# A second PSUM bank for the up product, one bank for the f, x and y transposes, and earlier conditioner steps

## The chip, the cores and the metric

The kernel runs on one core of a Trainium2 chip. The metric is the device time of one execution in microseconds (us); the median of several runs counts. The engines named below are PE (TensorE, matrix products and transposes), DVE (VectorE), ACT (ScalarE), POOL (GpSimd) and SP, which issues the DMAs.

## The reference, cut to what matters

Two layers are added to `x` (4 batches of 512 tokens by 512 channels). Each starts with a "conditioner", a recurrence along the tokens in both directions with a sigmoid gate, and goes on with a feed-forward part:

```python
x = x + _L0_ffn_ref(_L0_cond_ref(x, f, f, w0, u0, cond), gate_w, up_w, down_w)
x = x + _L1_ffn_ref(_L1_cond_ref(x, f, f, w1, u1, cond), router_w, Wa, Wb)

# conditioner of (r, k, v) = (x, f, f):
ek, ekv = exp(min(k, 30)), exp(min(k, 30)) * v
nf, df = forward scans a = a * decay + ekv, b = b * decay + ek; nb, db = the same backward
base = sigmoid(r) * (nf + nb - ekv + euk * v) / max(df + db - ek + euk, 1e-8)

# feed-forward of layer 0, every operand quantised in blocks of 32 to fp8 and back:
h = silu(q(y) @ q(gate_w).T) * (q(y) @ q(up_w).T)
out = q(h) @ q(down_w).T
```

Layer 1 has a router and eight experts instead; the change does not touch its work.

## The kernel before

The feed-forward part of layer 0 is one loop over 128 **units** of 128 rows by 512 columns: 48 blocks of the three weights ("w"), 16 tiles of the conditioner's result ("y": batch, tile of 128 tokens) and 64 blocks of the product h ("h": batch b, quarter q of the 2048 inner columns, token tile i). Each engine runs its own program through the same loop variable `u`, one **step** per unit, and the engines meet through semaphores only. So the order on each engine is fixed by hand, and a wait blocks all that stands behind it on that engine.

Every unit is quantised in the same way. DVE takes block maxima (L995) and scales (L1003, L1008), POOL divides (L528, `normalise`), ACT makes a rounding constant (L672) and two steps later DVE rounds (L971 `round_up`, L977 `round_off`), POOL multiplies back (L534, `dequantise`), ACT and POOL split the result in two f16 halves (L665 `high`, L539 `rest`), and a DMA transposes it.

An h unit is made so: PE multiplies the gate product into the bank `ps_gate` and the up product into the bank `ps_up` (12 matmuls each, L1207), ACT applies silu to the gate bank (L680, into one of two `silu` buffers), and DVE multiplies that with the up bank (L984, `product`) at the head of its step, right after `round_up`. In step u PE computes the gate and the up product of the next unit and between them the down product (`ps_o`, L1207) of an earlier one. The gate product waits for the previous silu, the up product for the previous DVE product, since each has one bank.

The conditioner is spread over the same steps. It works on **chunks** (j, c): j counts batches and c the four groups of 128 channels. `conditioner_steps` says in which step each chunk's stages run: the transpose of f on PE ("f") and of x ("x"), ACT's copy of f out of PSUM into the one buffer `fT` ("ft", L616, followed by two Exp, L624 and L625), ACT's tanh of x ("th", L620), three groups of scans and sums on DVE with help by POOL ("a1", "a2", "a3"), ACT's reciprocal by Ln and Exp ("ln", L629 to L633) and DVE's quotient ("b", L939 to L954). The row of numbers named `after` holds the lag of each stage behind the chunk's first step; for j = 2, 3 and 4, which run beside the h units of batches 1 to 3, chunks follow each other every four steps. ACT may overwrite `fT` only when the previous chunk's stage a3, which ends with `num` (L918), has read it. The chunks of j = 4 are layer 1's first.

All transposes on PE (w, f, x, y units) take two PSUM banks in turn, `ps_t` and `ps_m` (`turn`, `bank_free`). With `ps_gate`, `ps_up` and the four of `ps_o` all eight banks are in use. ACT's functions sit in tables: silu, tanh, and the pair Exp and Ln. A load of a table is an instruction of its own, put in by the compiler ahead of a function whose table is not there, or written by hand (L808).

In ACT's program a step runs in this order: rounding constant, `high`, ft, th, silu, the copy of a y tile ("y_source", L687), table load, ln, the two Exp.

Of the kernel before, what the change touches and what calls it, by code (L numbers as in the profile page):

```python
# [67 lines left out]
def conditioner_steps(begins):  # L68

    starts = [(0, 2, 4, 6), [begins[0] + 1 + 11 * c for c in range(4)]]  # L70
    starts += [[begins[b] - 8 + 4 * c for c in range(4)] for b in range(1, 4)]
    after = [(0, 1, 1, 2, 1, 1, 2, 2, 3), (0, 1, 1, 2, 3, 4, 5, 12, 13)] + [(0, 1, 1, 2, 2, 3, 4, 4, 5)] * 3
    plan = {stage: {} for stage in STAGES}
    for j, chunks in enumerate(starts):
        for c, step in enumerate(chunks):
            for stage, lag in zip(STAGES, after[j]):
                if j == 1 and c == 3 and lag == 12:
                    lag = 6
                plan[stage][step + lag] = (j, c)
    return plan  # L80


def product_steps(units, homes, begins):

    gates, ups, downs, sums = {}, {}, {}, {}
    for n, u in enumerate(homes):
        if n == 0:
            gates[u - 2], ups[u - 1] = n, n
        else:
            before = homes[n - 1]  # L90
            wide = u - before >= 4
            gates[before + 1 if wide else before], ups[before + 2 if wide else u - 1] = n, n
        wide = n < 12
        down = u + (7 if wide else 4)
        while down in downs:
            down += 1
        downs[down] = n
    return gates, ups, downs


def adaln_ffn(nc, x, f, cond, w0, u0, gate_w, up_w, down_w, w1, u1, router_w, moe_a, moe_b, out):
    NB, T, C = x.shape
# [30 lines left out]

    def transposed():

        order = []
        for u in range(NU + HALF):
            if HALF <= u and UNITS[u - HALF][0] == "w":
                order.append(UNITS[u - HALF])
            if u in COND["f"]:  # L140
                order.append(("f",) + COND["f"][u])
            if u in COND["x"]:
                order.append(("x",) + COND["x"][u])
            if u + 1 < NU and UNITS[u + 1][0] == "y":
                order.append(UNITS[u + 1])
        return order
    TURNED = transposed()
    TURN_OF = {task: k for k, task in enumerate(TURNED)}
    W_OF = {unit[1:]: n for n, unit in enumerate(unit for unit in UNITS if unit[0] == "w")}
    T_OF = {unit: n for n, unit in enumerate(unit for unit in UNITS if unit[0] != "w")}  # L150

# [10 lines left out]
    with ctx:  # L162
# [138 lines left out]
        s_up = sem("s_up")  # L301
# [69 lines left out]
        def constant_of(u):  # L371

            return ps_o[2 + u % 2][:, :]

        def turn(task):

            return ps_turn[TURN_OF[task] % 2]

        block = ctx.enter_context(nc.Block())

# [466 lines left out]
        def _(dve):  # L847
# [132 lines left out]
            def product(u, unit):  # L980
                g = N_OF[unit]
                dve.wait_ge(s_silu, g + 1)
                dve.wait_ge(s_up, g + 1)
                v.scalar_tensor_tensor(out=src[:, u % 4, :], in0=ps_up[:, :], scalar=-(2.0 ** (KH - KY - KW)),  # L984
                                       in1=silu[:, g % 2, :], op0=ALU.mult, op1=ALU.mult).then_inc(s_h, 1)

            def largest(u, unit, loads):
# [211 lines left out]
        def _(pe):  # L1199
# [17 lines left out]
            def consumed(task):  # L1217

                if task[0] == "w":
                    pe.wait_ge(s_tw_lo, W_OF[task[1:]] + 1)  # L1220
                elif task[0] == "y":
                    pe.wait_ge(s_ysrc, 4 * task[1] + task[2] + 1)
                elif task[0] == "f":
                    pe.wait_ge(s_fT, task[1] * KC + task[2] + 1)
                else:
                    pe.wait_ge(s_th, task[1] * KC + task[2] + 1)

            def bank_free(task):
                if TURN_OF[task] >= 2:
                    consumed(TURNED[TURN_OF[task] - 2])  # L1230

            def cond_f(j, c, bank_=None):
                if c == 0:
# [22 lines left out]
            def product(what, g):  # L1256

                b, q, i = STEPS[g]
                w, bank_, read, done = (wg, ps_gate, s_silu, s_gate) if what == "gate" else (wu, ps_up, s_h, s_up)
                if g:  # L1260
                    pe.wait_ge(read, g)
                if b == 0 and i == 0:
                    pe.wait_ge(s_tw_lo, W_OF[0 if what == "gate" else 1, q, 3] + 1)
                if q == 0 and what == "gate":
                    landed(("y", b, i))
                split_product(bank_[:, :], lambda a, k: yT[:, a, k, P * i:P * i + P],
                              lambda c, k: w[:, q, c, k, :], KC, True, True, done)
# [31 lines left out]
            def logits(b):  # L1299

                pe.wait_ge(s_rwl, 16)
                if isinstance(b, int) and b == 0:
                    pe.wait_ge(s_ce, (NB + 1) * KC * NCE)
                else:
                    pe.wait_ge(s_y1, b)
                pe.wait_ge(s_th, (b + (NB + 1)) * KC)
                for k in range(KC):
                    t.matmul(ps_m[0:NE + 1, :], rw[:, k, :], y_ch[:, k, :], start=k == 0, stop=False)
# [153 lines left out]
```

## Time and profile before

| | us |
|---|---|
| median of 3 runs | 1119.47 |
| lowest and highest | 1115.63 and 1120.36 |
| the profiled execution | 1115.99 |
| its span, first to last instruction | 1114.3 |

Over the span PE is busy 77%, DVE 77%, ACT 50% and POOL 52%. A share of busy time mixes stages: up to about 110 us the inputs come in, until about 340 us the weights are quantised beside batch 0, until about 765 us the h units of batches 1 to 3 run, and the experts of layer 1 fill the rest. In the rows of a timeline, a number in brackets at the end is the time that the engine stood idle before this row and, behind the arrow, what it waited for.

### The profile page before, as it was taken

To read this page: it belongs to the slowest core of one execution; us is meant where nothing else is said; L and a number is where in the kernel's file an instruction comes from. 1 tells how busy PE (TensorE), PEld (TensorE's weight loads), DVE (VectorE), ACT (ScalarE), POOL (GpSimd) and SP (SyncE) were. 2 spreads that over 40 slices of the span, in tenths; PEclk is the share of its full clock that TensorE was granted. 3 is DMA by queue.
4 is the path that set the end of the run, shared out by engine and by line. 5 is a ranking of instruction groups with operands and counts; after the bars stand their busy time and mean duration, and the time that the engine had idled before them with its cause. 6 is when DMAs were issued, how large, how long until landed. Compare 5 with 4: busy or idle time off the path is not lost.

```text
span 1114.3 us, 11470 instructions
## 1 busy us (share of the span) xinstructions
PE 862.8 (77%) x3768; PEld 388.2 (35%) x3768; DVE 860.3 (77%) x1268; ACT 555.1 (50%) x851; POOL 582.0 (52%) x453
## 2 busy tenths in 40 slices
PE   1213677767788999989999889998576976976997
PEld 1111333323343444434444444443232332332332
DVE  5788688899889989689895989856479499489421
ACT  5645646467566564555644666523343443443421
POOL 4344677667666766667665676646033233233211
PEclk9999978889798999999999999999787997988999
DMA  5011412213131234222215122153502021020021
GB/s 180 29 66 39 104 48 67 66 48 77 57 104 29 64 88 123 48 57 57 57 48 142 48 58 57 29 114 89 184 1 76 1 76 76 0 76 1 0 76 38
DMA packets 113692, 72.34 MB, mean 65 GB/s; under 512 B 88928, under 2 KB 93024, under 8 KB 112608
## 3 DMA queue, kind: packets, MB, share of 16 engines
q1 hardware_dynamic: 113632, 71.61, 23.0%
q8 instruction: 30, 0.49, 0.2%
q14 instruction: 30, 0.25, 0.1%
HBM read 42.23 MB, written 8.39 MB: 45 GB/s over the span
## 4 chain that ended last, share of the span: by engine, by line
PE 32%; DVE 30%; issue 15%; POOL 12%; ACT 9%; DMA 1%; SPq 0%; DVEq 0%; POOLq 0%; ACTq 0%
PE ps_gate L1207 9%; PE ps_up L1207 8%; PE ps_o L1207 6%; POOL qp L528 4%; POOL qp L534 4%; PE ps_o L1353 3%; POOL split L539 3%; DVE fwd_n L895 2%; DVE fwd_d L884 2%; DVE ekv L913 2%; DVE amax L995 2%; DVE y_two L947 2%; DVE scale L1003 2%; DVE src L984 2%; DVE qp L971 1%
## 5 line engine op out<-in xcount | busy, mean ns | idle before, releaser
L534 POOL TENSOR_TENSOR qp<-qp,scale 128x512 f32<-128x512 f32 x128 | 136.4, 1066 | 229.1 <-DVE qp L977 228.6
L1207 PE MATMUL ps_gate<-wg,yT 128*128 128x512 f16 x768 | 190.8, 402 | 12.7 <-ACT silu L680 12.7
L528 POOL TENSOR_TENSOR qp<-src,rinv 128x512 f32<-128x512 f32 x128 | 167.9, 1312 | 49.1 <-DVE rinv L1008 49.1
L1207 PE MATMUL ps_o<-wd,hx 128*128 128x512 f16 x768 | 181.6, 388 | 7.4 <-DMA hx<-split 7.3
L1207 PE MATMUL ps_up<-wu,yT 128*128 128x512 f16 x768 | 179.6, 384 | 5.0 <-DVE src L984 4.6
L665 ACT ACTIVATE split<-qp 128x512 f16<-128x512 f32 x80 | 50.4, 630 | 201.5 <-POOL qp L534 201.5
L539 POOL TENSOR_TENSOR split<-qp,split 128x512 f16<-128x512 f32 x80 | 122.1, 1526 | 13.1 <-ACT split L665 13.0
L1207 PEld LDWEIGHTS ps_gate<-wg,yT 128*128 128x128 f16 x768 | 78.2, 103 | 110.6 <-issue 19.4
L1207 PEld LDWEIGHTS ps_o<-wd,hx 128*128 128x128 f16 x768 | 76.1, 100 | 99.7 <-DMA hx<-split 8.6
L1207 PEld LDWEIGHTS ps_up<-wu,yT 128*128 128x128 f16 x768 | 75.6, 99 | 96.0 <-DVE src L984 6.6
L995 DVE TENSOR_REDUCE amax<-src 128x16 f32<-128x512 f32 x128 | 86.4, 675 | 23.1 <-ACT src L687 23.1
L971 DVE SCALAR_TENSOR_TENSOR qp<-ps_o,qp 128x512 f32<-128x512 f32 x128 | 85.2, 666 | 18.2 <-ACT ps_o L672 17.9
L556 POOL TENSOR_TENSOR wd<-qp,wd 128x512 f16<-128x512 f32 x32 | 42.4, 1325 | 108.8 <-ACT wd L739 108.8
L1353 PE MATMUL ps_o<-wu,wd 128*128 128x512 f16 x384 | 88.0, 380 | 2.0 <-ACT fT L712 2.0
L977 DVE SCALAR_TENSOR_TENSOR qp<-ps_o,qp 128x512 f32<-128x512 f32 x128 | 87.0, 680 | 0.1
L984 DVE SCALAR_TENSOR_TENSOR src<-ps_up,silu 128x512 f32<-128x512 f32 x64 | 43.7, 683 | 50.9 <-PE ps_up L1207 43.7
L546 POOL TENSOR_TENSOR ekv<-wg,wu 128x512 f32<-128x512 f32 x12 | 20.9, 1742 | 117.2 <-DVE wg L931 117.2
L1207 PE MATMUL ps_gate<-yT,wg 128*128 128x512 f16 x192 | 57.6, 463 | 31.1 <-DVE qp L1096 28.4
L672 ACT ACTIVATE ps_o<-qp 128x512 f32<-128x512 f32 x128 | 76.1, 595 | 6.9 <-POOL qp L528 6.1
L1207 PE MATMUL ps_up<-yT,wg 128*128 128x512 f16 x192 | 58.2, 467 | 13.3 <-DVE qp L1096 13.3
L1285 PE MATMUL ps_t<-ident,qp 128*128 128x128 f32 x104 | 22.6, 356 | 49.5 <-POOL qp L534 49.3
L913 DVE TENSOR_TENSOR_SCAN ekv<-dec,ini,fwd_n 128x512 f32<-128x512 f32 x32 | 57.1, 1785 | 0.0
(186 smaller groups left out, 1432.8 us busy)
## 6 DMA issues: line engine op xcount, KB each, us to landing
f_nat<-in_fside_BxSxS_dram SPq DMA_DIRECT2D x8, 1024.0 KB, 5.6
src<-in_L_ffn_gate_w_dram SPq DMA_DIRECT2D x16, 256.0 KB, 2.6
x_nat<-in_x_dram SPq DMA_DIRECT2D x4, 1024.0 KB, 8.1
x_res<-in_x_dram SPq DMA_DIRECT2D x16, 256.0 KB, 2.6
src<-in_L_ffn_up_w_dram SPq DMA_DIRECT2D x16, 256.0 KB, 2.6
src<-in_L_ffn_down_w_dram SPq DMA_DIRECT2D x16, 256.0 KB, 3.1
x_dram<-x_res SPq DMA_DIRECT2D x16, 256.0 KB, 2.6
x_nat<-x_dram SPq DMA_DIRECT2D x4, 1024.0 KB, 7.5
```

Of the source, the lines that this page charges most:

```text
L528: nc.gpsimd.tensor_tensor(blocks(qp[:, u % 4, :]), blocks(src[:, u % 4, :]), spread(rinv[:, u % 4, :]), ALU.mult).then_inc(s_qp, 1)
L534: nc.gpsimd.tensor_tensor(at, at, spread(scale[:, u % 4, :]), ALU.mult).then_inc(s_deq, 1)
L539: nc.gpsimd.tensor_tensor(split[:, n % 3, 1, :], qp[:, u % 4, :], split[:, n % 3, 0, :], ALU.subtract).then_inc(s_lo, 1)
L665: nc.scalar.activation(split[:, n % 3, 0, :], qp[:, u % 4, :], ACT.Copy).then_inc(s_hi, 1)
L672: nc.scalar.activation(constant_of(u), qp[:, u % 4, :], ACT.Abs, scale=1.0 / DOWN20 - 1.0).then_inc(s_rc, 1)
L913: v.tensor_tensor_scan(ekv[:, ::-1], dd, fwd_n[:, ::-1], ini[:, 0:1], ALU.mult, ALU.add).then_inc(s_cd, 1)
L971: v.scalar_tensor_tensor(out=q, in0=constant_of(u), scalar=LEAST, in1=q, op0=ALU.max, op1=ALU.add).then_inc(s_qt, 1)
L977: v.scalar_tensor_tensor(out=q, in0=constant_of(u), scalar=LEAST, in1=q, op0=ALU.max, op1=ALU.subtract).then_inc(s_nq, 1)
L984: v.scalar_tensor_tensor(out=src[:, u % 4, :], in0=ps_up[:, :], scalar=-(2.0 ** (KH - KY - KW)), in1=silu[:, g % 2, :], op0=ALU.mult, op1= ...
L995: v.tensor_reduce(amax[:, u % 2, :], blocks(src[:, u % 4, :]), AX.X, ALU.max, apply_absolute_value=True).then_inc(s_amax, 1)
L1207: ins = t.matmul(bank_, lhs(a, k), rhs(c, k), start=first and k == 0 and n == 0, stop=last and k == nk - 1 and n == 2)
L1353: ins = t.matmul(ps_o[i][:, :], mT[:, a, e % 4, P * i:P * i + P], wb[:, c, e, :], start=e == 0 and n == 0, stop=e == NE - 1 and n == 2)
```

## The change

There are four edits. The up product of the h units from number 17 on (numbers count h units; 16 to 63 are batches 1 to 3) takes `ps_m` for odd numbers and `ps_up` for even ones, and waits for the DVE product of the unit two before instead of one before. From the step of up product 17 on, all transposes use `ps_t` alone, so each waits until the one before has been copied out. The lags of j = 2, 3 and 4 put f, x, ft and th into the same step (0, 0, 0, 0 instead of 0, 1, 1, 2). For j = 1, a3 moves to the step of a2 (lag 4 instead of 5). The edit in `product_steps` gives the same numbers as before, and `logits` gets a wait for the last DVE product, since it writes `ps_m`.

```diff
--- before.py
+++ after.py
@@ -69,7 +69,7 @@
 
     starts = [(0, 2, 4, 6), [begins[0] + 1 + 11 * c for c in range(4)]]
     starts += [[begins[b] - 8 + 4 * c for c in range(4)] for b in range(1, 4)]
-    after = [(0, 1, 1, 2, 1, 1, 2, 2, 3), (0, 1, 1, 2, 3, 4, 5, 12, 13)] + [(0, 1, 1, 2, 2, 3, 4, 4, 5)] * 3
+    after = [(0, 1, 1, 2, 1, 1, 2, 2, 3), (0, 1, 1, 2, 3, 4, 4, 12, 13)] + [(0, 0, 0, 0, 2, 3, 4, 4, 5)] * 3
     plan = {stage: {} for stage in STAGES}
     for j, chunks in enumerate(starts):
         for c, step in enumerate(chunks):
@@ -89,7 +89,7 @@
         else:
             before = homes[n - 1]
             wide = u - before >= 4
-            gates[before + 1 if wide else before], ups[before + 2 if wide else u - 1] = n, n
+            gates[before + 1 if wide else (before - 0 if n > 17 else before)], ups[before + 2 if wide else (u - 1 if n > 17 else u - 1)] = n, n
         wide = n < 12
         down = u + (7 if wide else 4)
         while down in downs:
@@ -133,8 +133,9 @@
 
     def transposed():
 
-        order = []
+        order, at = [], {}
         for u in range(NU + HALF):
+            begun = len(order)
             if HALF <= u and UNITS[u - HALF][0] == "w":
                 order.append(UNITS[u - HALF])
             if u in COND["f"]:
@@ -143,9 +144,12 @@
                 order.append(("x",) + COND["x"][u])
             if u + 1 < NU and UNITS[u + 1][0] == "y":
                 order.append(UNITS[u + 1])
-        return order
-    TURNED = transposed()
+            at.update((task, u) for task in order[begun:])
+        return order, at
+    TURNED, AT_OF = transposed()
     TURN_OF = {task: k for k, task in enumerate(TURNED)}
+    WIDE = 16
+    LONE = next(k for k, task in enumerate(TURNED) if AT_OF[task] >= {n: u for u, n in UPS.items()}[WIDE + 1])
     W_OF = {unit[1:]: n for n, unit in enumerate(unit for unit in UNITS if unit[0] == "w")}
     T_OF = {unit: n for n, unit in enumerate(unit for unit in UNITS if unit[0] != "w")}
 
@@ -372,9 +376,14 @@
 
             return ps_o[2 + u % 2][:, :]
 
+        def up_bank(g):
+
+            return ps_m if g > WIDE and g % 2 else ps_up
+
         def turn(task):
 
-            return ps_turn[TURN_OF[task] % 2]
+            k = TURN_OF[task]
+            return ps_t if k >= LONE else ps_turn[k % 2]
 
         block = ctx.enter_context(nc.Block())
 
@@ -981,7 +990,7 @@
                 g = N_OF[unit]
                 dve.wait_ge(s_silu, g + 1)
                 dve.wait_ge(s_up, g + 1)
-                v.scalar_tensor_tensor(out=src[:, u % 4, :], in0=ps_up[:, :], scalar=-(2.0 ** (KH - KY - KW)),
+                v.scalar_tensor_tensor(out=src[:, u % 4, :], in0=up_bank(g)[:, :], scalar=-(2.0 ** (KH - KY - KW)),
                                        in1=silu[:, g % 2, :], op0=ALU.mult, op1=ALU.mult).then_inc(s_h, 1)
 
             def largest(u, unit, loads):
@@ -1226,8 +1235,13 @@
                     pe.wait_ge(s_th, task[1] * KC + task[2] + 1)
 
             def bank_free(task):
-                if TURN_OF[task] >= 2:
-                    consumed(TURNED[TURN_OF[task] - 2])
+                k = TURN_OF[task]
+                if k > LONE:
+                    consumed(TURNED[k - 1])
+                elif k >= 2:
+                    consumed(TURNED[k - 2])
+                    if k == LONE and k % 2:
+                        consumed(TURNED[k - 1])
 
             def cond_f(j, c, bank_=None):
                 if c == 0:
@@ -1256,8 +1270,13 @@
             def product(what, g):
 
                 b, q, i = STEPS[g]
-                w, bank_, read, done = (wg, ps_gate, s_silu, s_gate) if what == "gate" else (wu, ps_up, s_h, s_up)
-                if g:
+                w, bank_, read, done = (wg, ps_gate, s_silu, s_gate) if what == "gate" else (wu, up_bank(g), s_h, s_up)
+                if what == "up" and g > WIDE:
+                    pe.wait_ge(s_h, g - 1)
+                    if g == WIDE + 1:
+                        consumed(TURNED[LONE - 1])
+                        consumed(TURNED[LONE - 2])
+                elif g:
                     pe.wait_ge(read, g)
                 if b == 0 and i == 0:
                     pe.wait_ge(s_tw_lo, W_OF[0 if what == "gate" else 1, q, 3] + 1)
@@ -1301,6 +1320,7 @@
                 pe.wait_ge(s_rwl, 16)
                 if isinstance(b, int) and b == 0:
                     pe.wait_ge(s_ce, (NB + 1) * KC * NCE)
+                    pe.wait_ge(s_h, 16 * NB)
                 else:
                     pe.wait_ge(s_y1, b)
                 pe.wait_ge(s_th, (b + (NB + 1)) * KC)
```

On PE, at the last chunk of j = 3 beside batch 2, the order before is this; `f_nat` and `x_nat` are the transposes of f and x, `y_two` that of a y tile, and `ps_o` is a down product:

```order
L1207 MATMUL ps_gate<-wg,yT 128x512 x12
L1207 MATMUL ps_o<-wd,hx 128x512 x12
L1207 MATMUL ps_up<-wu,yT 128x512 x12
L1214 MATMUL ps_m<-ident,f_nat 128x128 x4
L1207 MATMUL ps_gate<-wg,yT 128x512 x12
L1207 MATMUL ps_o<-wd,hx 128x512 x12
L1207 MATMUL ps_up<-wu,yT 128x512 x12
L1214 MATMUL ps_t<-ident,x_nat 128x128 x4
L1207 MATMUL ps_gate<-wg,yT 128x512 x12
```

And this is the order of PE at the same place in the changed kernel:

```order
L1216 MATMUL ps_gate<-wg,yT 128x512 x12
L1216 MATMUL ps_o<-wd,hx 128x512 x12
L1216 MATMUL ps_up<-wu,yT 128x512 x12
L1223 MATMUL ps_t<-ident,f_nat 128x128 x4
L1223 MATMUL ps_t<-ident,x_nat 128x128 x4
L1216 MATMUL ps_gate<-wg,yT 128x512 x12
L1216 MATMUL ps_o<-wd,hx 128x512 x12
L1216 MATMUL ps_m<-wu,yT 128x512 x12
L1216 MATMUL ps_gate<-wg,yT 128x512 x12
```

The transpose of x moved ahead of three products to stand right behind that of f, into the same bank, and the next up product went to `ps_m`.

On ACT, for the same chunk, the order before begins with the copy of f out of PSUM; `ps_o<-qp` is the rounding constant and `split<-qp` is `high`:

```order
L616 ACTIVATE fT<-ps_m 128x512 [waits s_cd,s_ftr]
L680 ACT_TABLE_LOAD [waits s_h]
L680 ACTIVATE silu<-ps_gate 128x512 [waits s_gate]
L808 ACT_TABLE_LOAD
L624 ACTIVATE eku<-fT 128x512 [waits s_fT]
L625 ACTIVATE eku<-fT,uv 128x512
L672 ACTIVATE ps_o<-qp 128x512 [waits s_nq,s_qp]
L665 ACTIVATE split<-qp 128x512 [waits s_tp3,s_deq]
L620 ACT_TABLE_LOAD
L620 ACTIVATE th<-ps_t 128x512 [waits s_xtr]
L680 ACT_TABLE_LOAD [waits s_h]
L680 ACTIVATE silu<-ps_gate 128x512 [waits s_gate]
```

And this is ACT's order for it in the changed kernel:

```order
L625 ACTIVATE fT<-ps_t 128x512 [waits s_cd,s_ftr]
L629 ACTIVATE th<-ps_t 128x512 [waits s_xtr]
L689 ACTIVATE silu<-ps_gate 128x512 [waits s_h,s_gate]
L817 ACT_TABLE_LOAD
L638 ACTIVATE rd<-eku,tiny 128x512 [waits s_ce,s_cd]
L640 ACTIVATE rd<-rd,tiny 128x512 [waits s_ln]
L642 ACTIVATE rd<-rd 128x512 [waits s_ln]
L633 ACTIVATE eku<-fT 128x512 [waits s_fT]
L634 ACTIVATE eku<-fT,uv 128x512
L681 ACTIVATE ps_o<-qp 128x512 [waits s_nq,s_qp]
L674 ACTIVATE split<-qp 128x512 [waits s_tp2,s_deq]
L689 ACT_TABLE_LOAD [waits s_h]
```

The copy of f and the tanh now stand in one step ahead of that step's silu, with no table load between the three; in the whole program ACT has 28 rows less, all of them table loads.

## Rows read from the trace of the kernel before

**Rows 1.** Windows by stage: length, busy time (count) per engine, granted clock, DMA.

```profile
340.00:441.00 101.00, 94.77 (x435) 43.47 (x436) 95.51 (x127) 61.21 (x90) 67.70 (x49) 0.97 0.26 69
441.00:478.00 37.00, 36.93 (x180) 17.72 (x179) 23.57 (x40) 16.02 (x26) 23.58 (x21) 1.00 0.34 92
478.00:581.00 103.00, 95.10 (x452) 44.05 (x451) 94.57 (x125) 61.69 (x91) 69.42 (x50) 1.00 0.22 49
616.00:700.00 84.00, 78.74 (x372) 36.84 (x370) 77.95 (x105) 51.74 (x76) 57.27 (x42) 0.98 0.21 51
```

**Rows 2.** Groups by line, 317 to 702 us: busy, mean ns, idle before, releasers.

```profile
L1207 PE MATMUL ps_up<-wu,yT 128*128 128x512 f16 x525 | 122.2, 383 | 4.6 <-DVE src L984 4.6
L1207 PE MATMUL ps_gate<-wg,yT 128*128 128x512 f16 x517 | 120.6, 383 | 12.7 <-ACT silu L680 12.7
...
L995 DVE TENSOR_REDUCE amax<-src 128x16 f32<-128x512 f32 x56 | 37.8, 676 | 12.4 <-ACT src L687 12.4
...
L808 ACT ACT_TABLE_LOAD x23 | 29.5, 1283 | 0.4
L984 DVE SCALAR_TENSOR_TENSOR src<-ps_up,silu 128x512 f32<-128x512 f32 x43 | 29.4, 683 | 31.3 <-PE ps_up L1207 24.2 <-ACT silu L680 7.1
...
L680 ACT ACT_TABLE_LOAD x21 | 26.9, 1283 | 0.4
...
L620 ACT ACT_TABLE_LOAD x12 | 15.4, 1283 | 0.2
```

**Rows 3.** Timeline at the last chunk of j = 3: start, length, engine, operation.

```profile
538.63 0.60 PE L1214 MATMUL ps_m<-ident,f_nat 128*128 128x128 f32 x4
538.65 0.75 DVE L918 SCALAR_TENSOR_TENSOR num<-ekv,kb,fT 128x512 f32<-128x512 f32 x1
...
539.07 2.75 PE L1207 MATMUL ps_gate<-wg,yT 128*128 128x512 f16 x12
539.32 0.68 DVE L971 SCALAR_TENSOR_TENSOR qp<-ps_o,qp 128x512 f32<-128x512 f32 x1
539.92 0.68 DVE L984 SCALAR_TENSOR_TENSOR src<-ps_up,silu 128x512 f32<-128x512 f32 x1
...
542.89 0.58 ACT L616 ACTIVATE fT<-ps_m 128x512 f32<-128x512 f32 x1
```

**Rows 4.** Timeline two steps after a chunk's f, at its tanh.

```profile
492.81 1.28 ACT L620 ACT_TABLE_LOAD   x1
...
494.11 0.60 ACT L620 ACTIVATE th<-ps_m 128x512 f32<-128x512 f32 x1
494.72 1.28 ACT L680 ACT_TABLE_LOAD   x1
...
496.02 0.60 ACT L680 ACTIVATE silu<-ps_gate 128x512 f32<-128x512 f32 x1
...
496.65 0.69 DVE L984 SCALAR_TENSOR_TENSOR src<-ps_up,silu 128x512 f32<-128x512 f32 x1 [2.04 <-ACT silu L680]
...
496.67 2.76 PE L1207 MATMUL ps_gate<-wg,yT 128*128 128x512 f16 x12 [2.19 <-ACT silu L680]
```

**Rows 5.** Timeline at a tanh whose next unit is a y tile.

```profile
415.31 0.59 ACT L687 ACTIVATE src<-ps_m 128x512 f32<-128x512 f32 x1
...
415.93 0.69 DVE L995 TENSOR_REDUCE amax<-src 128x16 f32<-128x512 f32 x1 [2.54 <-ACT src L687]
```

**Rows 6.** Timeline of PE: two of its waits for the up bank, and one for silu.

```profile
561.56 2.76 PE L1207 MATMUL ps_up<-wu,yT 128*128 128x512 f16 x12 [0.73 <-DVE src L984]
564.71 2.76 PE L1207 MATMUL ps_gate<-wg,yT 128*128 128x512 f16 x12 [0.39 <-ACT silu L680]
...
573.45 2.76 PE L1207 MATMUL ps_gate<-wg,yT 128*128 128x512 f16 x12 [0.79 <-ACT silu L680]
...
651.17 4.45 PE L1207 MATMUL ps_up<-wu,yT 128*128 128x512 f16 x12 [2.97 <-DVE src L984]
```

**Rows 7.** Window behind that last wait, PE alone: length, busy, granted clock, DMA.

```profile
651.00:656.00 5.00, 4.83 (x17) 0.66 0.25 57
```

## The prediction

> **What bounds the kernel now.** I read the windows by stage first, then the groups by line of the stretch that the change touches, then timelines. The change touches 317 to 702 us. There the windows show two kinds of stage. Where the conditioner's chunks run (340 to 441, 478 to 581 and 616 to 700 us), DVE and PE are both nearly full: DVE is busy 95.5 of 101 us, PE 94.8, and the next two are alike [rows 1]. Between them (441 to 478 us) PE is busy 36.9 of 37 us and DVE 23.6: PE alone is the bound [rows 1]. So over the stretch DVE sets the pace in the chunk stages and PE in the gaps, and neither has room for a new wait in its own stage. ACT is at 60% and POOL at 67%, but a chain through ACT stands between the two: silu must end before DVE's product and before PE's next gate product.
>
> What the waits cost today: PE stands 12.7 us before gate products for silu and 4.6 us before up products for DVE; DVE stands 7.1 us before its product for silu (4 waits) and 12.4 us before maxima for the copy of a y tile [rows 2]. DVE's 24.2 us before products for PE's up product [rows 2] are the stages where PE is the bound.
>
> **The second up bank.** It frees the up product of the wait for the DVE product one unit back. PE's whole wait of this kind is 4.6 us [rows 2], so that is the bound above. I take 0. The wait of 0.73 us for an up product is followed by one of 0.39 us of the next gate product for silu [rows 6], and silu comes late because DVE is late: ACT's `high`, which stands ahead of silu, waits for POOL and POOL for DVE's rounding. An up product that starts earlier only waits longer behind it. Lower bound 0: the odd products merely write another bank.
>
> A rule of the Trainium skill speaks for the bank: Perfetto Trace Analysis, section "Optimization Strategy", says that the same gap coming back on the engine that should be saturated can mean too few buffers for the next tile. By it the up waits would go, 4.6 us; the rows agree that they exist, but put most of PE's standing before the gate bank, which stays single.
>
> **f, x, ft and th in one step.** What goes: ACT gets 28 table loads fewer, as the order shows, at 1.28 us each [rows 2], 36 us. ACT is not the bound, so this counts only where DVE or PE waited behind a load. The timeline shows the place: two steps after f, a load, the tanh, a second load and silu stand in a row from 492.81 to 496.62, and DVE then starts 2.04 and PE 2.19 us late [rows 4]. Now the tanh is away from there and silu has no load in front, 3.2 us less, so this wait goes. Four waits of that kind make 7.1 us [rows 2]; at the last of them I expect PE to be late by itself, which leaves 5. Where a y tile follows, its copy comes behind the same row of four, and DVE waits 2.54 us [rows 5]; three such waits, of which I count two and a half, since at the third ACT will still be behind: 6. Together 11 us come back.
>
> The Trainium skill, ScalarE: Activation LUTs, section "What ACT_TABLE_LOAD costs", adds a drain of about 1.38 us to the load of 1.283. The trace agrees with the load alone: the tanh starts 0.02 us after its load ends [rows 4]. With the drain the two loads would have cost 5.3 us in a row instead of 2.57; the sum goes by the rows.
>
> What comes: a chain. With one bank, the transpose of x waits until ACT has copied f out. ACT may copy f only when DVE's `num` of the previous chunk is done, and that is now in the same step. ACT takes the tanh next, which waits for x, and only then the silu, for which DVE's product and PE's next gate product wait. Before, the gate product starts while the transposes of f still drain, and DVE's product starts 0.6 us after the rounding that follows `num` [rows 3]. Now, from the end of `num`: copy 0.58, x 0.60 (as f), tanh 0.60, silu 0.60 [rows 3, 4], and four handoffs of about 0.05 (a silu that ended at 496.62 let PE go at 496.67 [rows 4]): 2.6 us. DVE fills 0.6 with `round_up` [rows 3], so it stands about 1.9. What is queued behind: on ACT silu, the y copy, ln and the two Exp; on PE all products; on DVE the whole step.
>
> There are twelve such chunks. In nine of them (the second to fourth of j = 2, 3, 4) DVE is the late engine: 9 x 1.9 = 17. Two of those have a y tile in the same step; DVE then waits for the y copy (0.59 [rows 5]) and for ln, which is pushed back: 1 more each, 2. In two I expect PE's transposes of f to end about 1 us after `num`, an estimate, since both engines are alike full there [rows 1]: 2 more. The first chunk of each j does not wait for `num`; it meets PE as the bound, with copy and x in the way (about 0.9), once with the tanh too, since a y tile follows (1.9): 3. Gross 24.
>
> Bounds: 0 per chunk if DVE found other work in front of its product, and 3.9 if a table load stood in the chain again (1.28 each [rows 4]); the order shows no load there, so I stay with 1.9.
>
> **PE at the end of a chunk stage.** PE idles during x, tanh and silu, so it leaves the last chunk about 6 us late where DVE is 3 to 5 late. It makes up the waits of 0.73, 0.39 and the like [rows 6], and by my estimate hands over about 1 us later than DVE alone would have it, once per batch: 3. Bounds 0 to 6.
>
> **The clock.** After PE had stood 2.97 us, twelve matmuls took 4.45 us instead of 2.76, and the window's granted clock was 0.66, between the two levels of 1.2 and 2.4 GHz [rows 6, 7]. After 2.19 us they took 2.76 [rows 4]. The chain leaves PE idle some 2.5 us, broken by x. So a chunk can cost 0 or 1.7 more. Where DVE is late, PE's slower products are covered. I take 3, two chunks; bounds 0 and 12 x 1.7 = 20.
>
> **a3 of j = 1 one step earlier.** DVE has the same work in the same order but for one step; in that stretch DVE has few gaps. POOL gets its next rounding result some 5 us later and the one after at the old time, so its work bunches. I take 0, bounds -2 and +6 over the four chunks. The added wait of the logits for the last DVE product is covered by the down products queued ahead of it on PE; without that cover it would cost one product of 0.68 us.
>
> **The sum.** 24 - 11 + 3 + 3 = 19 us slower. The profiled execution took 1116.0, so 1135; it lies 3.5 us below the median of the three runs, which spread over 4.7. Against the median: 1119.5 + 19 = 1138.
>
> **Rivals.**
> *The chain is paid for by what it frees.* If ACT's relief reached every wait that stands there now (DVE's 7.1 and 12.4, in all 19.5 [rows 2]) and PE came out of each chunk without a tail, 24 - 19.5 leaves 4: 1119 to 1125. Against it: a third of those 12.4 us belong to y tiles whose transposes now come later.
> *Faster.* PE's waits for silu and for the up bank, 17.3 us [rows 2], go, and the chain is hidden, because PE's second bank lets it run so far ahead that f is transposed long before and DVE has work to fill. Then 1119.5 - 17 = 1102 at best, some 1108. It decides at `num`: ACT's copy waits for it however early PE is, and behind `num` DVE has 0.6 us of other work [rows 3]; hiding takes 2.6. That speaks against it.
> *Much slower.* The clock falls in every chunk: 16 + 20, so 1155.
> *That the bank does nothing* needs no case: the order shows the odd up products in `ps_m`.
>
> **How the numbers follow.** Forecast (slower by 6 to 34): 0.68. Paid for: 0.13. Faster: 0.10. Much slower: 0.09. The runs before spread over 0.4%, so I call 0.5% (5.6 us) what a measurement can tell. Faster 0.10, within 0.13, slower 0.77. The range of 8 in 10 leaves out the much slower and the faster case: 1115 to 1154.
>
> **What would show it.** Right: in the changed profile DVE's product waits for silu about 2 us in the step after each chunk's f, some nine times and 17 to 20 us in all, and PE's gate product waits for the same silu; the waits of 2.04 and 2.54 us [rows 4, 5] are gone; PE's x transposes wait for the copy of f; 28 table loads fewer; the experts' stage keeps its length. Wrong: if the gate waits after f are under 1 us, if PE's matmuls behind them run at 4.45 us in most chunks, or if the time before 340 us changes by more than 3 us, then the chain, the clock or the a3 step was missized.

## The result and the profile after

The change makes the kernel slower.

| | before | after |
|---|---|---|
| median of the runs | 1118.67 us (4 runs, 1115.63 to 1120.36) | 1147.05 us (4 runs, 1146.12 to 1148.58) |
| ratio, 95% interval | | 1.0258 [1.0232, 1.0284] |
| profiled execution, its span | 1116.0, 1114.3 | 1148.6, 1146.9 |

The forecast was 1138 in a range of 1115 to 1154. The direction is right and the time lies in the range, but the change costs 28 us by the medians (26 to 32 by the interval) where the sum had 19. The profiled execution of after is the slowest of its four and that of before lies near the fastest of its runs, so the two traces are 32.6 us apart.

Where the time went is read from one stretch, from the first transpose of f of j = 2 to the first norms product; it does the same 1992 matmuls in both. The windows first (length, busy time and count of PE, PEld, DVE, ACT and POOL, granted clock, DMA), before:

```profile
318.92:770.20 451.28, 424.14 (x1992) 197.02 (x1991) 379.47 (x532) 246.60 (x367) 292.86 (x218) 0.99 0.27 65
```

and after:

```profile
320.22:804.49 484.27, 441.52 (x1992) 202.39 (x1992) 374.18 (x533) 212.31 (x340) 292.67 (x219) 0.95 0.24 61
```

The stretch is 33.0 us longer. PE was busy 17.4 us longer with the same matmuls, at a granted clock of 0.95 instead of 0.99, and it stood 15.6 us longer (484.27 - 441.52 = 42.75, against 27.14). Ahead of the stretch 1.3 us are lost and behind it 1.7 us gained, so the loss lies in it. Busy and idle time of any engine add up to the stretch (DVE is busy 5.3 us less and stands 38.3 us longer, and ACT is busy 34 us less), so this split alone does not say which engine sets the pace; that has to be read from who waits for whom.

The groups by line of the same stretch (count, busy, mean ns, idle time before and what ended it) say which matmuls and which waits; of before, with two lines that [rows 2] have for a shorter window:

```profile
L1207 PE MATMUL ps_gate<-wg,yT 128*128 128x512 f16 x612 | 142.2, 383 | 12.7 <-ACT silu L680 12.7
...
L1207 PE MATMUL ps_o<-wd,hx 128*128 128x512 f16 x600 | 139.4, 382 | 0.1
...
L984 DVE SCALAR_TENSOR_TENSOR src<-ps_up,silu 128x512 f32<-128x512 f32 x52 | 35.6, 684 | 50.9 <-PE ps_up L1207 43.7 <-ACT silu L680 7.1
...
L1214 PE MATMUL ps_m<-ident,x_nat 128*128 128x128 f32 x32 | 4.9, 274 | 2.4 <-ACT fT L616 2.4
```

and of after:

```profile
L1216 PE MATMUL ps_gate<-wg,yT 128*128 128x512 f16 x612 | 154.4, 406 | 10.0 <-ACT silu L689 10.0
L1216 PE MATMUL ps_o<-wd,hx 128*128 128x512 f16 x600 | 141.9, 387 | 0.0
...
L1223 PE MATMUL ps_t<-ident,x_nat 128*128 128x128 f32 x48 | 9.2, 322 | 24.5 <-ACT fT L625 21.1 <-DMA x_nat<-in_x_dram 1.9 <-ACT wd L666 1.5
...
L993 DVE SCALAR_TENSOR_TENSOR src<-ps_up,silu 128x512 f32<-128x512 f32 x28 | 19.2, 685 | 30.1 <-PE ps_up L1216 25.7 <-ACT silu L689 4.4
L993 DVE SCALAR_TENSOR_TENSOR src<-ps_m,silu 128x512 f32<-128x512 f32 x24 | 16.5, 688 | 45.7 <-PE ps_m L1216 34.9 <-ACT silu L689 10.8
L1004 DVE TENSOR_REDUCE amax<-src 128x16 f32<-128x512 f32 x64 | 43.2, 676 | 15.3 <-ACT src L696 15.3
```

Three things stand out. PE now waits 21.1 us before the transposes of x for ACT's copy of f; in the same stretch of before that is 2.4. The gate products, 612 in both, take 12.2 us longer and their wait for silu is hardly smaller, 10.0 for 12.7. And DVE's waits before its product for PE's up product rise in this stretch from 43.7 to 25.7 + 34.9 = 60.6 us, while PE's own waits for DVE's product, 4.6 us [rows 2], are gone: behind the chain it is PE that is late, not DVE.

One chunk in the timeline of after, the last of j = 3, the one that [rows 3] show (start, length):

```profile
555.41 0.60 PE L1223 MATMUL ps_t<-ident,f_nat 128*128 128x128 f32 x4
556.55 0.75 DVE L927 SCALAR_TENSOR_TENSOR num<-ekv,kb,fT 128x512 f32<-128x512 f32 x1
557.22 0.68 DVE L980 SCALAR_TENSOR_TENSOR qp<-ps_o,qp 128x512 f32<-128x512 f32 x1
557.39 0.60 ACT L625 ACTIVATE fT<-ps_t 128x512 f32<-128x512 f32 x1 [4.41 <-DVE num L927]
558.04 1.11 PE L1223 MATMUL ps_t<-ident,x_nat 128*128 128x128 f32 x4 [2.03 <-ACT fT L625]
559.19 0.60 ACT L629 ACTIVATE th<-ps_t 128x512 f32<-128x512 f32 x1 [1.20 <-PE ps_t L1223]
559.69 0.59 ACT L689 ACTIVATE silu<-ps_gate 128x512 f32<-128x512 f32 x1
...
560.31 0.69 DVE L993 SCALAR_TENSOR_TENSOR src<-ps_up,silu 128x512 f32<-128x512 f32 x1 [2.41 <-ACT silu L689]
560.33 5.00 PE L1216 MATMUL ps_gate<-wg,yT 128*128 128x512 f16 x12 [1.18 <-ACT silu L689]
```

The chain is there link by link: num, copy of f, x, tanh, silu, then DVE's and PE's products together. PE ends its f at 556.01 and stands for 2.03 and 1.18 us, with only x between. Then twelve gate products take 5.00 us, where in [rows 3] they took 2.75. The window over them, PE alone, has a granted clock near the lower of its two levels:

```profile
560.00:565.40 5.40, 5.07 (x14) 0.55 0.01 3
```

In the stretch up to 760 us eight gate products of after take 4.0 to 5.0 us each; six of them follow the 1.18 us wait at a chunk and one stands directly behind x. Two down products are slow as well, 5.32 and 4.40 us; both stand behind the waits of a chunk with a y tile. So each of the nine chunks that are not the first of their j has slow products behind it. Before, one gate, one up and one down product of some 4.45 us stand in that stretch.

### The profile page after: what moved, and what is told of

Read it like the earlier page. It is cut to its first block, busy times and chain, and to the rows that moved or that the text cites. A ratio compares the mean times of both kernels' runs of the same rounds, so it can differ in the third digit from the quotient of the medians.

```text
span 1146.9 us, 11444 instructions
## 1 busy us (share of the span) xinstructions
PE 876.0 (76%) x3768; PEld 392.6 (34%) x3768; DVE 854.6 (75%) x1268; ACT 520.1 (45%) x823; POOL 579.0 (50%) x453
## 4 chain that ended last, share of the span: by engine, by line
PE 39%; DVE 29%; issue 12%; ACT 9%; POOL 8%; DMA 2%; SPq 0%; DVEq 0%; ACTq 0%; POOLq 0%
PE ps_gate L1216 11%; PE ps_o L1216 8%; PE ps_up L1216 7%; PE ps_m L1216 3%; PE ps_o L1373 3%; POOL qp L537 3%; DVE ekv L922 3%; POOL qp L543 3%; DVE fwd_d L893 2%; DVE fwd_n L904 2%; DVE y_two L956 2%; DVE amax L1004 2%; PE ps_t L1223 1%; DVE scale L1012 1%; DVE src L993 1%
## 5 line engine op out<-in xcount | busy, mean ns | idle before, releaser
L1216 PE MATMUL ps_gate<-wg,yT 128*128 128x512 f16 x768 | 201.4, 418 | 10.0 <-ACT silu L689 10.0
L548 POOL TENSOR_TENSOR split<-qp,split 128x512 f16<-128x512 f32 x80 | 119.5, 1494 | 28.6 <-ACT split L674 28.5
L1216 PEld LDWEIGHTS ps_gate<-wg,yT 128*128 128x128 f16 x768 | 80.7, 106 | 117.4 <-issue 32.2
L1216 PE MATMUL ps_up<-wu,yT 128*128 128x512 f16 x480 | 111.4, 382 | 0.3 <-ACT wu L666 0.3
L980 DVE SCALAR_TENSOR_TENSOR qp<-ps_o,qp 128x512 f32<-128x512 f32 x128 | 85.4, 667 | 24.4 <-ACT ps_o L681 24.1
L565 POOL TENSOR_TENSOR wd<-qp,wd 128x512 f16<-128x512 f32 x32 | 42.5, 1329 | 108.4 <-ACT wd L748 108.4
L1216 PEld LDWEIGHTS ps_up<-wu,yT 128*128 128x128 f16 x480 | 47.3, 99 | 55.3 <-issue 2.7
L1216 PE MATMUL ps_m<-wu,yT 128*128 128x512 f16 x288 | 66.1, 379 | 0.0
L1012 DVE TENSOR_SCALAR scale<-amax 128x16 f32<-128x16 f32 x128 | 52.9, 413 | 2.3
```

Source lines behind the costliest of these rows:

```text
L548: nc.gpsimd.tensor_tensor(split[:, n % 3, 1, :], qp[:, u % 4, :], split[:, n % 3, 0, :], ALU.subtract).then_inc(s_lo, 1)
L980: v.scalar_tensor_tensor(out=q, in0=constant_of(u), scalar=LEAST, in1=q, op0=ALU.max, op1=ALU.add).then_inc(s_qt, 1)
L1012: v.tensor_scalar(scale[:, u % 4, :], amax[:, u % 2, :], 1.0 / (FP8_MAX * DOWN20), EPS * 2.0 ** power / DOWN20, ALU.mult, ALU.max).then_in ...
L1216: ins = t.matmul(bank_, lhs(a, k), rhs(c, k), start=first and k == 0 and n == 0, stop=last and k == nk - 1 and n == 2)
```

## The experiments

Each run is compared with the kernel before on its own chip; us are medians. Line numbers are those of each run's own kernel.

**One up bank again.**

```
 def up_bank(g):
-    return ps_m if g > WIDE and g % 2 else ps_up
+    return ps_up
...
-if what == "up" and g > WIDE:
-    pe.wait_ge(s_h, g - 1)
...
-elif g:
+if g:
     pe.wait_ge(read, g)
```

> The changed kernel with its second up bank taken away again: all up products in ps_up, each waiting for the DVE product one unit back; ps_m then stands unused until the logits, and the transposes keep their single bank. Theory (the chain from num to silu makes the loss, the second up bank is worth nothing): 1147, within 2 us. Rival (the up bank pays, and hides part of the loss): 1150 to 1152, at most the 4.6 us that PE waited for ps_up before the change, with those waits back in the profile. Second rival (the odd products in ps_m themselves cost something): 1143 or less.

Measured: 1146.3, ratio 1.0237 [1.0210, 1.0264], against 1.0258 for the whole change. Inside the change the second up bank is worth nothing that can be told. The 4.6 us of waits for ps_up [rows 2] that it could have taken away are gone without it too, from 317 to 760 us:

```profile
L1216 PE MATMUL ps_up<-wu,yT 128*128 128x512 f16 x569 | 130.6, 379 | 0.0
```

PE's up product no longer waits for DVE, since PE is the late one. What the bank would give by itself in the kernel before was not run. So the rule that the prediction weighed for it (the Trainium skill, Perfetto Trace Analysis, "Optimization Strategy": the same gap coming back can mean too few buffers) is neither borne out nor refuted: the gap went without a second bank here.

**The a3 of j = 1 alone.**

```
-... (0, 1, 1, 2, 3, 4, 5, 12, 13)] + ...
+... (0, 1, 1, 2, 3, 4, 4, 12, 13)] + ...
```

> The kernel before with the a3 of j = 1 one step earlier and nothing else. By the prediction 0, bounds -2 and +6: 1117 to 1125. In the changed kernel the first f of j = 2 starts 1.3 us later than before, so up to 2 us slower is the likeliest if that shift is its doing, 1119 to 1121; a rival is that it pays, under 1116.

Measured: 1118.01, ratio 1.0011 [0.9998, 1.0023]. Nothing that can be told; the 1.3 us by which the stretch starts later in the trace of after are within that.

**The lags alone, with two transpose banks and one up bank.**

```
-[(0, 1, 1, 2, 2, 3, 4, 4, 5)] * 3
+[(0, 0, 0, 0, 2, 3, 4, 4, 5)] * 3
```

> The kernel before with one part of the change alone: f, x, the copy of f and tanh of the batches j = 2 to 4 in one step (0, 0, 0, 0); two transpose banks, one up bank, a3 of j = 1 as before. x can now be transposed beside the copy of f, so the chain from num to silu is copy 0.6, tanh 0.6, silu 0.6 without x's 0.65. Theory (the chain is the cause, the bank only adds x to it): DVE's product waits about 1.3 us per chunk instead of 1.95, PE's x transposes no longer wait for the copy of f; 12 to 19 us slower than before, 1131 to 1138. Rival (the single transpose bank by itself is the cost): 1119 within 3 us.

Measured: 1138.22, ratio 1.0168 [1.0144, 1.0192]. The time is at the upper edge of what was expected. So the lags make some 19 of the 28 us, and the single bank on top of them the rest; the single bank without the lags was not run. The groups from 317 to 760 us:

```profile
L1207 PE MATMUL ps_gate<-wg,yT 128*128 128x512 f16 x583 | 142.2, 396 | 24.4 <-ACT silu L680 24.4
...
L1214 PE MATMUL ps_t<-ident,x_nat 128*128 128x128 f32 x32 | 4.9, 276 | 3.6 <-ACT wd L657 3.2 <-DMA x_nat<-in_x_dram 0.4
```

x no longer waits for the copy of f. PE goes on from f through x to the next gate product and stands there instead: 24.4 us for silu. DVE has seven waits for silu, six of them of 1.10 or 1.11 us and one of 2.35; 1.3 a chunk was expected.

**Silu ahead of the copy of f.**

```
+if u in GATES:
+    silu_of(UNITS[HOMES[GATES[u]]])
 if u in COND["ft"]:
     ...cond_x...
 if u in COND["th"]:
     ...cond_tanh...
-if u in GATES:
-    silu_of(UNITS[HOMES[GATES[u]]])
```

> The changed kernel with one edit in ACT's step: silu stands ahead of the copy of f and of tanh instead of behind them. The chain num, copy, x, tanh stays, with its single bank, but no silu hangs on it. Theory: DVE's waits of about 1.95 us for silu and PE's of 1.18 us before gate products behind each chunk go, most of the 28 us come back: 1119 to 1127; what is left is PE's wait for the copy of f before x. Rival (PE's standing before x, in one bank, makes the loss): 1140 or more. It would be faster than the kernel before if the 28 table loads saved count: under 1115.

Measured: 1137.43, ratio 1.0164 [1.0142, 1.0187]. Neither expectation: 10 us come back, not 20 to 28, and the time stays under the rival's 1140. The groups from 317 to 760 us show why:

```profile
L1216 PE MATMUL ps_gate<-wg,yT 128*128 128x512 f16 x585 | 137.0, 385 | 8.2 <-ACT silu L689 8.2
...
L1223 PE MATMUL ps_t<-ident,x_nat 128*128 128x128 f32 x48 | 9.0, 318 | 26.1 <-ACT fT L625 21.6 <-ACT wd L666 3.2 <-DMA x_nat<-in_x_dram 1.3
```

The wait for silu behind x is gone, and with it all but two of the slow gate products (mean 385 ns). PE's 21.6 us before x are all still there. Freeing silu, and with it the products of DVE and PE that wait for it, is not enough. The window of the same work, from the first f of j = 2 to the first norms product, separates the two parts:

```profile
322.62:793.09 470.47, 427.93 (x1993) 198.77 (x1992) 370.02 (x533) 212.03 (x340) 290.47 (x219) 0.98 0.25 63
```

PE stands 42.5 us, as in after, its matmuls take 13.6 us less, and the stretch is 13.8 us shorter. Had DVE's lateness covered the slow matmuls, PE would now stand that much longer instead; between these two executions they count in full.

**Two fT buffers.** In the change, num of the previous chunk still reads fT; with two in turn the copy of f need not wait for it.

```
-if not (isinstance(j, int) and j == 0):
-    act.wait_ge(s_cd, j * NCD)
-nc.scalar.activation(fT[:, :], turn(("f", ...
+if j >= 2:
+    act.wait_ge(s_cd, (j - 1) * NCD)
+nc.scalar.activation(fT_two[:, c % 2, :], turn(("f", ...
...
 def cond_e(layer, j, c):
     act.wait_ge(s_fT, j + 1)
+    if j:
+        act.wait_ge(s_cd, j * NCD)
```

> The changed kernel with two fT buffers in turn: ACT's copy of f waits for the num two chunks back, and the Exps into ek and eu take over the wait for the num of the chunk before. So the chain copy, x, tanh, silu starts at the end of the transposes of f, which in the changed kernel end 1.0 to 2.8 us ahead of num in eight of twelve chunks. Theory (the link num to copy of f is what sets the chain's start): DVE's waits for silu fall from 1.95 to under 1 us each, 10 to 15 us come back: 1132 to 1138. Rival (the chain starts at PE's transposes anyway, since PE is late): 1145 or more.

Measured: 1124.71, ratio 1.0050 [1.0031, 1.0069]. 22 of the 28 us come back, more than either theory gave. The same chunk in its timeline:

```profile
541.07 0.60 PE L1226 MATMUL ps_t<-ident,f_nat 128*128 128x128 f32 x4
541.70 0.60 ACT L626 ACTIVATE fT_two<-ps_t 128x512 f32<-128x512 f32 x1 [2.76 <-PE ps_t L1226]
...
542.35 0.66 PE L1226 MATMUL ps_t<-ident,x_nat 128*128 128x128 f32 x4 [0.69 <-ACT fT_two L626]
542.51 0.75 DVE L930 SCALAR_TENSOR_TENSOR num<-ekv,kb,fT_two 128x512 f32<-128x512 f32 x1
...
544.16 0.69 DVE L996 SCALAR_TENSOR_TENSOR src<-ps_up,silu 128x512 f32<-128x512 f32 x1 [0.30 <-ACT silu L692]
```

And PE's gate product behind it, with the window of the same work:

```profile
544.19 4.45 PE L1219 MATMUL ps_gate<-wg,yT 128*128 128x512 f16 x12 [1.18 <-ACT silu L692]
...
320.78:777.34 456.56, 424.91 (x1992) 196.39 (x1991) 378.50 (x533) 211.91 (x340) 292.51 (x219) 0.99 0.26 64
```

The copy follows f at once and ends before num begins. PE stands 0.69 us before x instead of 2.03, and DVE 0.30 instead of 2.41. The gate product is still slow at this chunk, but no other chunk of the stretch has one: over the stretch PE's matmuls take 0.8 us more than before, and PE stands 4.5 us more. The bank, the lags and the order are those of the change; the chain's start has moved, and the Exps wait for num in the copy's place. As a control the same buffers in the kernel before, with the same edit:

> The kernel before with two fT buffers and nothing else: a control for e4_two_fT. Theory (the second buffer pays only where the copy of f shares its step with num): 1116 to 1120, no difference. Rival (it is worth the 22 us of e4_two_fT or a good part of them in any kernel): 1110 or less.

Measured: 1117.38, ratio 0.9993 [0.9980, 1.0006]. So the second buffer is no gain by itself; in these runs it pays only where the copy of f shares its step with num.

**Products that nobody reads, in PE's waits.** On top of the kernel with one up bank:

```
 cond_f(j * KC + c, c)
+fill(j, c, FILL.get((j, c), 0))
...
 cond_x(j * KC + c, c)
+fill(j, c, 3 if (j, c) in FILL else 0)
...
+FILL = {(2, 2): 6, (2, 3): 7, (3, 1): 17, (3, 2): 1, (3, 3): 7,
+        (4, 1): 11, (4, 2): 13, (4, 3): 6}
+        t.matmul(ps_m[:, :], wd[:, 0, 0, 0, 0:P], wd[:, 0, 0, 0, :], start=True, stop=True)
```

> The changed kernel with one up bank (as in e1_one_up, so ps_m is free) and with products of 128x512 that nobody reads, into ps_m, in PE's waits of eight chunks: 1 to 17 of them after the transposes of f, as many as the wait before x held, and 3 after those of x. They use nothing that others wait for and are to end before the wait does; they only keep PE from standing. Theory (part of the loss is the clock: after the chain a gate product takes 4.0 to 4.5 us instead of 2.75, six such in e1_one_up, about 1.5 us each, and PE is the late engine there): the gate products are back at 2.75, the waits stay, 5 to 9 us come back against e1_one_up: 1137 to 1141. Rival (the slow products are covered by DVE's lateness): 1144 to 1148.

Measured: 1139.49, ratio 1.0205 [1.0179, 1.0231], against 1146.3 and 1.0237 [1.0210, 1.0264] without the products. Each beside the kernel before on its own chip, that is 22.0 us of loss instead of 27.3; the two intervals overlap, so the times alone do not show a gain. In the traces the same work takes 471.32 us instead of 477.88, and one slow gate product is left of six:

```profile
L1216 PE MATMUL ps_gate<-wg,yT 128*128 128x512 f16 x576 | 134.0, 383 | 9.5 <-ACT silu L689 9.5
...
L1427 PE MATMUL ps_m<-wd 128*128 128x512 f16 x92 | 22.5, 379 | 0.0
```

The gate products are back at 383 ns, the value of before. At the last chunk of j = 3 x still starts 2.3 us after the end of f (552.38, f until 550.05), but most of that is filled. In these two traces more work on PE goes with the clock kept and with a shorter stretch. The Trainium skill, TensorE: Matmul & The Clock Gate, Part 1, says that the gate is set by how busy PE has been of late; the trace agrees: at this chunk the window over the gate product is granted 1.00, not 0.55.

```profile
554.00:557.00 3.00, 2.78 (x13) 1.00 0.00 0
```

**Both links loosened.** First the lags and silu ahead of the copy, with two transpose banks:

> The kernel before (two transpose banks, one up bank, a3 of j = 1 as it was) with the lags (0, 0, 0, 0) and with silu ahead of the copy of f in ACT's step: neither the x transposes nor silu stand behind num any more. Theory (the loss is all in two links, copy of f before x in one bank and tanh before silu; the early f, x and tanh by themselves cost nothing): nothing is lost, and with 28 table loads fewer the gate waits of 12.7 us shrink: 1108 to 1119. Rival (the lags cost something else, PE standing elsewhere): 1125 or more.

Measured: 1127.28, ratio 1.0093 [1.0071, 1.0116]: the rival's side. x no longer waits for the copy of f nor silu for tanh of its step, and 10 us are still lost. ACT's queue in the timeline behind the num of one chunk:

```profile
632.24 1.35 DVE L918 SCALAR_TENSOR_TENSOR num<-ekv,kb,fT 128x512 f32<-128x512 f32 x1
...
633.68 0.60 ACT L616 ACTIVATE fT<-ps_m 128x512 f32<-128x512 f32 x1 [3.47 <-DVE num L918]
...
634.79 1.28 ACT L808 ACT_TABLE_LOAD   x1
...
638.65 0.71 ACT L625 ACTIVATE eku<-fT,uv 128x512 f32<-128x512 f32 x1
...
640.41 1.28 ACT L680 ACT_TABLE_LOAD   x1
...
641.71 0.60 ACT L680 ACTIVATE silu<-ps_gate 128x512 f32<-128x512 f32 x1
```

ACT stands 3.47 us at the copy of f, and then has everything of the step before it: tanh, a load, Relu, Ln and Exp of the previous chunk, two Exps, the next step's two, another load, and the silu of the next step, 8.6 us from the copy to the end of that silu. PE's gate product waits 4.75 us for it:

```profile
642.36 4.39 PE L1207 MATMUL ps_gate<-wg,yT 128*128 128x512 f16 x12 [4.75 <-ACT silu L680]
```

From 317 to 760 us PE waits 18.6 us before gate products for silu, 12.7 before, and 8.0 before y tiles for the copy of f, 0.7 before. So a third thing hangs on num: whatever ACT has queued behind the copy. Then the whole change with both edits, silu first and two fT buffers:

> The changed kernel, whole, with both links loosened: two fT buffers as in e4_two_fT and silu ahead of the copy of f as in e3_silu_first. Theory: PE's 7.1 us before x in e4_two_fT stay, its 16.5 us before gate products shrink to about 8 as in e3_silu_first: 1112 to 1119. Rival (the single bank with the early lags keeps a cost of its own): 1123 or more.

Measured: 1119.13, ratio 1.0013 [1.0000, 1.0027]. No more than 0.3% is left of the loss, and bank, lags and up banks are those of the change. The window of the same work is that of before to within 0.6 us:

```profile
318.63:770.48 451.85, 424.33 (x1992) 196.16 (x1991) 376.54 (x533) 211.97 (x340) 291.72 (x219) 0.99 0.26 65
```

All 28 saved loads are saved in it, and it is not faster than before.

**The copy of f one step behind num.** The kernel before with other lags, and then with silu first as well:

```
-[(0, 1, 1, 2, 2, 3, 4, 4, 5)] * 3
+[(0, 1, 1, 1, 2, 3, 4, 4, 5)] * 3
```

> The kernel before with the lags (0, 1, 1, 1) for the batches j = 2 to 4: f in its step, x, the copy of f and tanh together one step later, so that tanh and silu share their table as in the change, but the copy of f stands a step behind num instead of in its step. Two transpose banks, one up bank. Beside e2_lags_only (1138, the same with all four in one step). Theory (what costs is that ACT's queue stands at the copy of f for a num of the same step): the loss of e2_lags_only goes, 1114 to 1122. Rival (tanh ahead of silu, in one step, costs wherever it stands): 1128 or more.

Measured: 1128.34, ratio 1.0098 [1.0082, 1.0113], the rival's figure, but not by the rival's reason: this run does not do what its expectation says. ACT's timeline at one chunk:

```profile
520.39 0.58 ACT L616 ACTIVATE fT<-ps_t 128x512 f32<-128x512 f32 x1
520.99 1.28 ACT L620 ACT_TABLE_LOAD   x1
522.28 0.60 ACT L620 ACTIVATE th<-ps_m 128x512 f32<-128x512 f32 x1
522.90 1.28 ACT L680 ACT_TABLE_LOAD   x1
524.20 0.60 ACT L680 ACTIVATE silu<-ps_gate 128x512 f32<-128x512 f32 x1
```

In after tanh and silu follow the copy with no load (559.19 and 559.69 above); there a silu came last before them. Here, a step later, the Ln and Exp of the chunk before have run in between, and both tanh and silu get a load: 3.8 us from the end of the copy to the end of silu, 2.6 of them loads, and PE waits 18.6 us for silu from 317 to 760 us. The copy itself does not wait for num here. This run alone doesn't settle the link; the next one does better.

> As e9_lag1 and silu ahead of the copy of f in ACT's step; a version that may beat both. Theory: PE's waits before gate products fall below the 12.7 us of the kernel before, since no load stands ahead of silu and nothing behind num: 1108 to 1117. Rival (the waits left are DVE's and POOL's, ACT no longer counts): 1117 to 1121.

Measured: 1116.16, ratio 0.9985 [0.9968, 1.0002]; the same as before. The groups from 317 to 760 us:

```profile
L1207 PE MATMUL ps_gate<-wg,yT 128*128 128x512 f16 x612 | 142.2, 382 | 4.7 <-ACT silu L680 4.7
...
L620 ACT ACT_TABLE_LOAD x2 | 2.6, 1283 | 0.0
```

Beside the run with everything in one step, the silu first and two banks (1127.28), only the step of x, the copy of f and tanh differs: 11 us. The gate waits fall from 12.7 to 4.7, but PE then waits 7.2 us, 0.7 before, for the copy of f ahead of y tiles, whose bank f holds, and the time stays: over the stretch PE stands 3.4 us less than before and its matmuls take 3.1 us more. The 2 tanh loads that are left of 12 make 10 loads fewer, not 28. Last, the same with two fT buffers:

> As e10_lag1_silu_first and with two fT buffers. Theory (a step behind num the copy of f does not wait for it): within 2 us of e10_lag1_silu_first. Rival (the copy still waits for num there): 3 us or more faster than e10_lag1_silu_first.

Measured: 1116.09, ratio 0.9987 [0.9975, 0.9999], equal to the run without. A step behind num the copy does not wait for it. No version beats the kernel before by 0.5%.

## Why the prediction was right in its sign, and low

**The chain.** Right as a mechanism: it stands in the timeline link by link, and with its start moved (two fT buffers) 22 of 28 us go, with silu's place changed as well all but 2. Its price on DVE was near at the single chunk: 1.95 us at three chunks, the forecast's figure, and up to 3.20 at others. But there are seven such waits and 15.2 us (4.4 + 10.8), where the text had nine and 17, and one of the seven (1.28) is a silu that waited behind all that ACT had queued, not behind tanh.

**PE's tail and clock, the step that failed.** The sum put the chain's price on DVE, 24 gross, and gave PE 3 for a tail and 3 for the clock. Measured, PE stands 15.6 us longer over the stretch and its matmuls take 17.4 us longer. Two premises were off. The text had the copy of f held up by `num` at DVE's pace and PE arriving with it; in fact the transposes of f end about 1.0 us or more (up to 4.7) ahead of the end of num in eight of twelve chunks (556.01 and 557.30 in the timeline above), so PE stands before x, 1.7 to 4.6 us at seven chunks and 21.1 in all, then mostly 1.18 more, and only after that runs its gate product. And DVE was called the late engine of the chunk stages, though [rows 1] do not decide that: in two of the three windows PE is the busier one (95.10 to 94.57, 78.74 to 77.95). Behind each chain PE is later, so what it loses is paid, and the text's reason for a small term, that DVE's lateness covers PE's slower products, does not hold: in the run with silu first PE stands as long as in after, its matmuls take 13.6 us less, and the stretch is 13.8 us shorter.

**The clock.** Named as an unknown with bounds 0 and 20 and taken as 3, two chunks. All nine chunks that share their step with the num of the chunk before have slow products behind them, seven of them gate products; these take 12.2 us more over the stretch, the down products 2.5. The text's own mark for a mis-sized clock, slow products in most chunks, is met. The size differs between executions: the traced one of after is the slowest of its four, and in that of the run with one up bank, equal to it by the medians, the matmuls take 10.0 us longer than before and PE stands 16.7 longer.

**What comes back.** Forecast 11: 5 from silu behind tanh's loads, 6 from y copies. The old waits of 2.04 and 2.54 us are gone, and the 28 loads too (of 58 in the stretch 30 are left). But DVE's waits for y copies rose, from 12.4 to 15.3, since the y copy now stands behind x and the chain, up to 5.1 us. And with the chain loosened and the 28 loads still saved the time is that of before. So no run shows these 11 us; what the loads are worth by themselves is not separated, as other waits remain in that run. If they were worth little, a term that was too large and PE's terms, too small, partly hid each other, and that the time lies within the range is in part luck.

**The rest.** The second up bank 0: inside the change confirmed by the run without it. The a3 of j = 1, 0 with bounds -2 and +6: confirmed, 0.5 us. The experts' stage keeps its length: 344.1 us from the norms product to the end before, 342.4 after. The single transpose bank was counted as the x in the chain, 0.6 a chunk. On top of the lags it makes 8 to 9 us, each run beside the kernel before on its own chip (1138.22 with two banks and 1146.3 with one; with silu first 1127.28 and 1137.43), some 0.7 for each of twelve chunks: near it, though it is PE that pays it.

**The rivals.** Nothing of the paid-for case: relief on ACT showed in no time. The faster case fell where the text said that it would be decided, at num. The much slower one was nearer than its 0.09: 1147.05 lies about halfway between the forecast's 1138 and its 1155, and of the 20 us that it adds for the clock, 12.2 are in the gate products of the traced execution.

What stays open: how large the clock's part is in a usual execution, 10.0 and 17.4 us in the two traces. The products that nobody reads reached eight of twelve chunks, and by the times their gain is not clear of noise. The second up bank in the kernel before and the single transpose bank without the lags were not run.

## What to carry to other kernels

When operations are drawn together into one step to save table loads, look first at what the earliest of them waits for: all that the queue holds behind it, and all that other engines hold behind that, then starts no earlier. Price such a chain on every engine that stands for it, the bound engine's own idle time and its clock afterwards included, and not on the engine where the wait was found first. A second buffer for the tile that links the two ends of the chain can then be worth more than a second bank for the products: here 22 us to nothing.

## What the runs showed that was not expected

Matmuls whose result nobody reads did not make the kernel slower: 92 of them in the profile, 22.5 us of PE's time, and the loss was 22.0 us with them and 27.3 without, though the intervals overlap.

Saved table loads showed as time in no run. The Trainium skill, ScalarE: Activation LUTs, section "Table sets: the hidden batching unit", advises to batch activations by set. By the traces a load takes 1283 ns, yet the run with 28 fewer and the chain loosened ended at 1119.13 against 1117.49. ACT is busy for less than half of that run's span, and the run still has other waits, for silu and before x, which may hide what the loads give.
